# Summing the last expert outputs by batch instead of by block, with GpSimd as a third adder

## What was changed

The eight batches are loaded by eight transfers of 256 KB instead of four of 512 KB: even batches on SyncE's queue, odd ones on ScalarE's. ScalarE scales batches 1, 3, 5 and 7 in place. VectorE adds batches 0, 2, 4 and 6 with the fused operation, and then the scaled batch 7; GpSimd, which had no part in this before, adds the scaled batches 1, 3 and 5. Eight stores of 128 KB follow in the order 0, 2, 1, 4, 3, 6, 5, 7. The four buffers are the same; a batch is one half of a buffer.

```diff
--- before.py
+++ after.py
@@ -44,6 +44,9 @@
 PHASES = ((0, 5), (5, 2), (7, NT - 7))
 KNOWN = (BATCH - 3, BATCH - 2, BATCH - 1)
 BT = BLK // P
+SUMMED = (0, 2, 4, 6, 7)
+SCALED = (1, 3, 5, 7)
+ADDED = (1, 3, 5)
 
 LN1, LN2, LN3, LN4 = 0, 4, 4 + BATCH, 4 + BATCH + NBLK
 
@@ -320,6 +323,14 @@
             eng.wait_ge(sem("k_slotted0"), 2 * 16 * HEADS)
             eng.wait_ge(sem("k_slotted1"), 16 * HEADS)
 
+        def batch_sums(b):
+
+            return y_in[b // 2][:, 2 * (b % 2):2 * (b % 2) + 2, :, :]
+
+        def load_sums(eng, b):
+
+            eng.dma_start(batch_sums(b), y_tiles[:, 2 * b:2 * b + 2, :, :]).then_inc(sem(f"y_landed{b}"), 16)
+
         block = ctx.enter_context(nc.Block())
 
 
@@ -455,21 +466,21 @@
                 load_rows(n)
                 load_weights(n)
 
-            def load_sums(k):
-                sp.dma_start(y_in[k][:, :, :, :], y_tiles[:, BT * k:BT * k + BT, :, :]).then_inc(sem(f"y_landed{k}"), 16)
-
             for i in range(3):
                 sp.wait_ge(sem(f"y_out{i}"), 32 * ((NT - 1 - i) // 3 + 1))
-            load_sums(0)
-            load_sums(2)
-            def store(k):
-                sp.dma_start(out_tiles[:, BT * k:BT * k + BT, :], x3d[:, BT * k:BT * k + BT, :])\
-                  .then_inc(sem("stored"), 16)
-
-            for n, k in enumerate((0, 2, 1, 3)):
-                sp.wait_ge(sem("x_final"), 2 * n + 2)
-                store(k)
-            sp.wait_ge(sem("stored"), 16 * NBLK)
+            for b in range(0, BATCH, 2):
+                load_sums(sp, b)
+
+            def store(b):
+                sp.dma_start(out_tiles[:, 2 * b:2 * b + 2, :], x3d[:, 2 * b:2 * b + 2, :]).then_inc(sem("stored"), 16)
+
+            for n, b in enumerate((0, 2, 1, 4, 3, 6, 5, 7)):
+                if b in ADDED:
+                    sp.wait_ge(sem("x_added"), 2 * ADDED.index(b) + 2)
+                else:
+                    sp.wait_ge(sem("x_final"), 2 * SUMMED.index(b) + 2)
+                store(b)
+            sp.wait_ge(sem("stored"), 16 * BATCH)
 
 
         @block.gpsimd
@@ -676,6 +687,14 @@
                 scatter(n)
                 if n == 0:
                     sort_rows(BATCH - 1)
+
+            for n, b in enumerate(ADDED):
+                pool.wait_ge(sem("y_scaled"), SCALED.index(b) + 1)
+                xb = x3d[:, 2 * b:2 * b + 2, :]
+                for j in range(2):
+                    pool.tensor_tensor(xb, xb, batch_sums(b)[:, :, j, :], ALU.add).then_inc(sem("x_added"), 1)
+                    if j == 0:
+                        pool.wait_ge(sem("x_added"), 2 * n + 1)
 
 
         @block.scalar
@@ -850,26 +869,19 @@
             act.wait_ge(sem("top_gap"), 1)
             act.activation(soft[:, 1, :], soft[:, 0, :], ACT.Exp).then_inc(sem("top_exp"), 1)
 
-            def load_sums(k):
-                act.dma_start(y_in[k][:, :, :, :], y_tiles[:, BT * k:BT * k + BT, :, :]).then_inc(sem(f"y_landed{k}"), 16)
-
             for i in range(3):
                 act.wait_ge(sem(f"y_out{i}"), 32 * ((NT - 1 - i) // 3 + 1))
-            load_sums(1)
-            load_sums(3)
-
-            def scale_sums(k):
-
-                act.wait_ge(sem(f"y_landed{k}"), 16)
+            for b in range(1, BATCH, 2):
+                load_sums(act, b)
+
+            act.wait_ge(sem("v_step"), 49)
+            for b in SCALED:
+                act.wait_ge(sem(f"y_landed{b}"), 16)
                 for j in range(2):
-                    for i in range(BT):
-                        yb = y_in[k][:, i, j, :]
-                        ins = act.activation(yb, yb, ACT.Identity, scale=weight[:, BT * k + i, j:j + 1])
+                    for i in range(2):
+                        yb = batch_sums(b)[:, i, j, :]
+                        ins = act.activation(yb, yb, ACT.Identity, scale=weight[:, 2 * b + i, j:j + 1])
                 ins.then_inc(sem("y_scaled"), 1)
-
-            act.wait_ge(sem("v_step"), 49)
-            scale_sums(1)
-            scale_sums(3)
 
 
         @block.vector
@@ -1400,27 +1412,28 @@
                                   wbuf[n % WB][:, B2P:B2P + DM].unsqueeze(1).broadcast_to([P, 2, DM]), ALU.add)\
                    .then_inc(sem("y_ready"), 1)
 
-            def add_scaled(n, k):
-
-                dve.wait_ge(sem("y_scaled"), n - 1)
-                xb = x3d[:, BT * k:BT * k + BT, :]
+            def add_sums(b):
+
+                n = 2 * SUMMED.index(b)
+                dve.wait_ge(sem(f"y_landed{b}"), 16)
                 for j in range(2):
-                    dve.tensor_tensor(xb, xb, y_in[k][:, :, j, :], ALU.add).then_inc(sem("x_final"), 1)
+                    for i in range(2):
+                        xb = x3d[:, 2 * b + i, :]
+                        ins = dve.scalar_tensor_tensor(xb, batch_sums(b)[:, i, j, :], weight[:, 2 * b + i, j:j + 1], xb,
+                                                       ALU.mult, ALU.add)
+                    ins.then_inc(sem("x_final"), 1)
                     if j == 0:
-                        dve.wait_ge(sem("x_final"), 2 * n + 1)
-
-            def add_sums(n, k):
-
-                dve.wait_ge(sem(f"y_landed{k}"), 16)
+                        dve.wait_ge(sem("x_final"), n + 1)
+
+            def add_scaled(b):
+
+                n = 2 * SUMMED.index(b)
+                dve.wait_ge(sem("y_scaled"), SCALED.index(b) + 1)
+                xb = x3d[:, 2 * b:2 * b + 2, :]
                 for j in range(2):
-                    for i in range(BT * k, BT * k + BT):
-                        xb = x[:, i * P:(i + 1) * P]
-                        ins = dve.scalar_tensor_tensor(xb, y_in[k][:, i - BT * k, j, :], weight[:, i, j:j + 1], xb,
-                                                       ALU.mult, ALU.add)
+                    dve.tensor_tensor(xb, xb, batch_sums(b)[:, :, j, :], ALU.add).then_inc(sem("x_final"), 1)
                     if j == 0:
-                        ins.then_inc(sem("x_final"), 1)
-                        dve.wait_ge(sem("x_final"), 2 * n + 1)
-                ins.then_inc(sem("x_final"), 1)
+                        dve.wait_ge(sem("x_final"), n + 1)
 
             unrolled(step_c, BATCH)
             for n in range(NT):
@@ -1437,10 +1450,11 @@
                     begin_tiles(2)
             shares()
             dve.wait_ge(sem("v_step"), 49)
-            add_sums(0, 0)
-            add_sums(1, 2)
-            add_scaled(2, 1)
-            add_scaled(3, 3)
+            for b in SUMMED:
+                if b in SCALED:
+                    add_scaled(b)
+                else:
+                    add_sums(b)
 
 
         @block.tensor
```

## What the kernel has to compute

```python
x = x + jnp.tanh(g_xattn[0]) * _L0_xattn_ref(_layernorm(x), ctx_1024, ...)
x = x + jnp.tanh(g_ffn[0]) * _L0_ffn_ref(_layernorm(x), ...)
x = x + jnp.tanh(g_xattn[1]) * _L1_xattn_ref(_layernorm(x), ctx_1024, ...)
x = x + jnp.tanh(g_ffn[1]) * _L1_ffn_ref(_layernorm(x), ...)

def _L1_ffn_ref(x, gate_w, gate_b, w1, b1, w2, b2):   # 8 experts, K = 2
    gates = xf @ gate_w + gate_b
    scores, idx = jax.lax.top_k(gates, K)
    g = jax.nn.softmax(scores, axis=-1)
    Wte = jnp.zeros((T, E)).at[jnp.arange(T)[:, None], idx].add(g)
    def body(acc, p):
        w1e, b1e, w2e, b2e, we = p
        h = jax.nn.gelu(xf @ w1e + b1e, approximate=False)
        y = h @ w2e + b2e
        return (acc + we[:, None] * y, None)
```

## Baseline

| what | us |
|---|---|
| median of 3 runs (393.43 to 395.67) | 395.38 |
| the profiled execution's own time | 393.81 |
| its span in the trace | 392.1 |
| VectorE busy in the span | 261.1 |
| ScalarE busy in the span | 202.0 |
| GpSimd busy in the span | 161.4 |

### Profiler output for the unedited kernel

How to read it: one execution, slowest core, us unless ns; L and a number is a source line. 1 busy time by engine, 2 the same in 40 slices (tenths; PEclk the granted TensorE clock), 3 DMA queues, 4 the chain that set the end, 5 groups by cost and what they waited for, 6 DMA issues and landing times.

```text
span 392.1 us, 7394 instructions
## 1 busy us (share of the span) xinstructions
PE 307.4 (78%) x2316; PEld 248.3 (63%) x2317; DVE 261.1 (67%) x870; ACT 202.0 (52%) x411; POOL 161.4 (41%) x293
## 2 busy tenths in 40 slices
PE   1898972633577899999999999986698999999800
PEld 0787751103235678777877787763587999999800
DVE  4788885998865988787979797947275232223216
ACT  1465742739434667655665656565244453443504
POOL 4613351802627001407173634535627654544510
PEclk9999995655556999999999999999599999999965
DMA  7766725551100111102010101003745788777155
GB/s 200 273 244 235 273 37 72 85 114 18 30 10 2 40 23 27 36 17 54 22 49 22 50 22 48 9 22 101 215 140 180 227 244 256 220 231 240 36 169 172
DMA packets 30618, 43.76 MB, mean 112 GB/s; under 512 B 5075, under 2 KB 24086, under 8 KB 30198
## 3 DMA queue, kind: packets, MB, share of 16 engines
q1 hardware_dynamic: 25798, 35.71, 31.9%
q0 software_dynamic: 3008, 6.23, 5.1%
q10 hardware_dynamic: 1776, 1.38, 1.1%
HBM read 21.99 MB, written 15.01 MB: 94 GB/s over the span
## 4 chain that ended last, share of the span: by engine, by line
PE 41%; POOL 17%; issue 17%; DVE 13%; DMA 7%; ACT 3%; DVEq 1%; POOLq 0%; SPq 0%; ACTq 0%
PE bank L1449 37%; POOL y_rows L670 11%; DMA k_all<-k_hi 4%; DVE nmax L1191 2%; POOL k_all L315 2%; DMA y_in<-y_rows 2%; DVE xn L926 2%; POOL sorted_rows L617 2%; PE bank L1697 1%; PE bank L1709 1%; POOL x L558 1%; DMA x<-in_x 1%; POOL rstd L500 1%; DVE h L1105 1%; PE bank L1491 1%
## 5 line engine op out<-in xcount | busy, mean ns | idle before, releaser
L833 ACT ACTIVATE probs<-bank 128x512 f32<-128x512 f32 x128 | 71.0, 596 | 43.9 <-PE bank L1449 43.4
L1191 DVE TENSOR_REDUCE nmax<-bank 128x2 f32<-128x512 f32 x128 | 81.9, 680 | 5.3 <-PE bank L1449 4.6
L844 ACT ACTIVATE hid<-bank,wbuf 128x256 f32<-128x256 f32 x92 | 39.6, 474 | 50.8 <-PE bank L1449 50.8
L670 POOL DMA_INDIRECT y_rows<-yout,to_row x46 | 44.2, 960 | 40.2 <-DVE yout L1398 32.3
L1449 PE MATMUL bank<-q_st,k_quad 128*128 128x256 f32 x256 | 55.4, 306 | 0.8 <-ACT probs L833 0.7
L1449 PE MATMUL bank<-k_quad,q_st 128*128 128x256 f32 x256 | 53.7, 297 | 2.2 <-DVE nmax L1191 1.1
L1449 PE MATMUL bank<-xg_t,wbuf 128*128 128x256 f32 x184 | 45.7, 393 | 2.4 <-issue 1.8
L1449 PEld LDWEIGHTS bank<-q_st,k_quad 128*128 128x128 f32 x256 | 38.1, 190 | 11.9 <-ACT probs L833 11.2
L1449 PE MATMUL bank<-wbuf,hid 128*128 128x128 f32 x368 | 45.0, 275 | 0.5 <-DVE yout L1398 0.5
L1449 PEld LDWEIGHTS bank<-k_quad,q_st 128*128 128x128 f32 x256 | 40.7, 198 | 4.5 <-DVE nmax L1191 2.0
L1449 PEld LDWEIGHTS bank<-wbuf,hid 128*128 128x128 f32 x368 | 43.0, 192 | 0.8 <-DVE yout L1398 0.7
(11 more groups left out here) (237 smaller groups left out, 588.7 us busy)
## 6 DMA issues: line engine op xcount, KB each, us to landing
wbuf<-in_moe_pack SPq DMA_DIRECT2D x23, 578.0 KB, 4.1
sorted_rows<-zeros SPq DMA_DIRECT2D x15, 572.0 KB, 4.2
k_quad<-k_all SPq DMA_DIRECT2D x64, 48.0 KB
xg<-sorted_rows SPq DMA_DIRECT2D x23, 132.0 KB, 3.5
ctx_in<-in_ctx SPq DMA_DIRECT2D x8, 128.0 KB, 2.7
x<-in_x SPq DMA_DIRECT2D x4, 256.0 KB, 4.7
k_all<-k_hi SPq DMA_DIRECT2D x16, 64.0 KB
k_all<-k_lo SPq DMA_DIRECT2D x16, 64.0 KB
```

What stands on the lines that cost most here:

```text
L670: pool.indirect_dma_start(out=y_rows[:, :], out_offset=bass.IndirectOffsetOnAxis(ap=to_row[n % 4][:, i:i + 1], axis=0), in_=yout[n % 3][:, ...
L833: act.activation(probs[quad % 2][:, j, :, :], bank[2 + j % 2][:, :] .rearrange("p (r s) -> p r s", r=2), ACT.Exp, scale=SC1)\
L844: act.activation(hid[n % 2][:, ch, :], bank[ch][:, 0:SLOT], ACT.Gelu, bias=wbuf[n % WB][:, B1P + ch:B1P + ch + 1]).then_inc(sem("gelued"), 1)
L1191: dve.tensor_reduce(nmax[m.par][:, gp, qt, :, j], bank[QUERY_BANKS[u % 3]][:, :].rearrange("p (r s) -> p r s", r=2), AX.X, ALU.max, negate ...
```

## On the chip

Change in run time: +0.43%.

Over 20 runs of each the changed kernel took 396.95 us (395.43 to 400.06) and the kernel before 395.42 us (393.43 to 397.95): a ratio of 1.0043, with a 95% interval of 1.0023 to 1.0062. It is 1.5 us slower by the medians, and outside the forecast's range of 390.9 to 394.8 us. The profiled executions have spans of 394.6 us and, before, 392.1 us. The time up to the first load of the last stage differs a little from run to run, so I compare the stage itself, from the issue of its first load to the end of the span: 394.6 - 376.50 = 18.1 us after, 392.1 - 376.25 = 15.8 us before. Nearly all of the 2.5 us by which the two profiled executions differ lies there.

The account below looks back on a forecast made before the run. Loads bound the last stage: last landing 384.9 + scaling 1.2 + adds 0.7 = 386.8 us, with 2.7 us behind it a span end near 389.5 us, 2.6 us earlier. 395.38 - 2.6 gives 392.8 us, range 390.9 to 394.8 us.

Parts of the forecast that it names:

- The loads: After the last scattered row: loads set the pace, the four pairs of batches landing at about 380.5, 382.0, 383.4 and 384.9 us.
- GpSimd is off the path: Last stage: GpSimd's adds at 605 ns fit, with batch 5 scaled at about 384.7 us and added at 385.9 us.
- the same 2.7 us: End of the kernel: time from VectorE's last add to the end of the span, kept at 2.7 us as before.
- VectorE end at 386.8 us: Batch 7 after the last landing: 384.9 us, plus 1.2 us for four scalings, plus about 0.7 us for two half-size adds.
- way to a longer time: Six GpSimd adds at 1551 ns last until 391.0 us, delaying stores of batches 5 and 7: about 397 us; slower: chance 0.05.

## Looking back

### Why the prediction was wrong

The prediction expected 392.8 us, and the kernel took 396.95 us.

**The loads were read rightly.** The prediction said that the same bytes in smaller transfers would land the first batch at about 380.5 us and the last one at 384.9 us. The first landed at 379.95 us, and the last no later than about 385.0 us, when ScalarE, busy without a pause, began on it.

**Main cause: "GpSimd is off the path" is the step that failed.** The prediction gave GpSimd 605 ns for each add, found batch 5 added in time, and took the same 2.7 us from the last add to the end. But GpSimd's work is not over with its last add. The program ends with a drain on every engine, an instruction of its own that in these traces ends only behind the engine's last other instruction: 7.75 us behind it on GpSimd. In the kernel before GpSimd's last scatter ended at 374.93 us, the drain at 382.7 us, and the stores only at 391.7 us. The change moved the end of GpSimd's last instruction to 386.6 us, so the drain ended at 394.3 us and the span at 394.6 us, while SyncE had all stores landed by 391.2 us: the drain set the end, 3.1 us behind the stores. Three measurements show it. The kernel before, with a late memset of 0.1 us on GpSimd that nothing uses, took 397.4 us (1.0066 of before). The changed kernel with a drain put between the scatters and the adds took 394.27 us (0.998 of before), and its drain at the end was over 0.08 us behind the last add. With GpSimd's adds given back to VectorE, and all else of the change kept, the kernel took 394.03 us (0.996 of before, 0.993 to 0.999). The evidence lay in the profile of the kernel before, as a drain of 10.2 us on GpSimd that cost nothing there; the prediction read only rows of busy time, in which drains do not appear.

**Second cause: the adds were priced each for itself.** The prediction had VectorE end at 386.8 us; it ended at 388.71 us. Beside GpSimd's six adds six of VectorE's fused operations took 0.80 to 0.88 us in place of 0.35 us, one for each add, and GpSimd's adds took 723 ns where 605 ns had been assumed. With memsets of the same length on GpSimd, which read nothing (the sums of three batches were left out), the fused operations were at 344 to 353 ns again. The Trainium skill, "SBUF — State Buffer", section "SBUF: two separate sides", says that GpSimd and VectorE have a pair of ports in common that one instruction holds to its end, and that a VectorE operation with two SBUF inputs competes for it only with a GpSimd operation that reads SBUF; here the adds slowed VectorE and the memsets did not, which agrees, and so does one long fused operation for each add, ended 0.15 us behind it. The prediction named a slowdown of GpSimd's adds beside VectorE as its way to a longer time, at 1551 ns for each add and 397 us. The total came close by luck: the adds took half of that, it was VectorE that was slowed more, and neither set the end: with memsets and a quick VectorE the kernel still took 397.84 us, because GpSimd finished as late. Only once the early drain is there does the contention show: 15.6 us from the first load to the end with the adds, 14.1 us with memsets.

**The sum.** From the first load's issue to the end the forecast had 389.5 - 376.25 = 13.2 us; the changed kernel took 18.1 us. An early drain takes off 2.5 us, and memsets in place of the adds another 1.4 us; 14.1 us are left. Of the remaining 0.9 us, 0.4 us lie before VectorE's last add ends (10.9 us behind the first load's issue, where the forecast had 10.5 us) and 0.5 us behind it (3.2 us where 2.7 us was forecast): there GpSimd, held by the early drain, finished 0.4 us after VectorE, and a store waited for it. Without GpSimd's part the stage took 14.0 us against 15.8 us before: a gain of 1.8 us where 2.6 us was forecast, because VectorE then has all the adds and ends 11.7 us behind the first load's issue.

### What to carry to other kernels

An engine's last instruction need not be its end: before giving late work to an engine that had finished early, look at its drain on the program's last line, and ask when it would end behind the new work. If GpSimd issued transfers, as here 94, either leave it idle at the end or let it drain while it waits anyway. And a helper that reads SBUF beside VectorE's two-input operations may give back as waiting what it takes over as work: here three batches added by GpSimd brought no gain that the runs show (394.27 us with them and a drain ahead of them, 394.03 us with VectorE adding all).

### What the runs showed of the hardware that was not expected

GpSimd's drain cost about 0.08 us for each transfer that GpSimd itself had issued since its last drain: 7.75 us behind the last instruction with 94, 1.7 us with 20, 0.4 us with 4, 0.08 us with none. With 94 it was the same whether the last transfer had just been issued (kernel before) or 11 us earlier (changed kernel), so waiting does not wear it off. One drain in the middle of the experts' work took 7.1 us with 74 transfers, 1 us above that line, and that is not explained. Beside an add of GpSimd, which reads two operands from SBUF, a fused operation of VectorE took 0.80 to 0.88 us in place of 0.35 us; beside a memset of the same length it took 0.34 to 0.35 us. TensorE, put to work on the sums after 9.6 us of waiting, ran with its clock granted at 0.50 (1.2 GHz) for about 4 us; its matmuls of 256 columns took 0.62 to 0.67 us on average until 388.3 us and 0.38 to 0.41 us after that.
